# Six-stage transformer kernel: attention biases on GpSimd, strip rows in fewer transfers, split first weights, new order

**Trace summary.** How to read it: one execution, slowest core, us unless ns; L and a number is a source line. 1 busy time by engine, 2 the same in 40 slices (tenths; PEclk the granted TensorE clock), 3 DMA queues, 4 the chain that set the end, 5 groups by cost and what they waited for, 6 DMA issues and landing times.

```text
span 1001.4 us, 22879 instructions
## 1 busy us (share of the span) xinstructions
PE 899.0 (90%) x8757; PEld 632.4 (63%) x8757; DVE 654.1 (65%) x1643; ACT 678.6 (68%) x1949; POOL 250.9 (25%) x481
## 2 busy tenths in 40 slices
PE   5998899997967597895899999999999999999996
PEld 5996669984755454453555557665755755577775
DVE  6767686668699765667587778773637645464642
ACT  4667796657542583566677787787797788874642
POOL 0000115000317033143314105532213311233232
PEclk9999999999978797799899999999999999999998
DMA  3000000002000103001010000101000100000000
GB/s 102 1 1 1 2 2 2 1 1 72 14 16 11 37 12 111 1 7 36 14 31 19 20 7 18 26 7 37 12 2 12 33 1 2 1 2 7 7 7 11
DMA packets 20668, 17.63 MB, mean 18 GB/s; under 512 B 11152, under 2 KB 19472, under 8 KB 19728
## 3 DMA queue, kind: packets, MB, share of 16 engines
q1 hardware_dynamic: 20560, 16.16, 5.7%
HBM read 12.75 MB, written 3.41 MB: 16 GB/s over the span
## 4 chain that ended last, share of the span: by engine, by line
PE 64%; DVE 16%; ACT 9%; SPq 3%; issue 3%; DMA 2%; POOL 2%; POOLq 0%; DVEq 0%; ACTq 0%
PE ps_T L931 12%; PE ps_T L949 7%; PE ps_T L966 6%; ACT scores L1209 6%; PE ps_T L1143 5%; PE ps_T L1131 5%; PE ps_T L1098 5%; PE ps_T L975 4%; PE ps_T L1076 3%; PE ps_T L1083 2%; DVE least L1468 2%; PE ps_T L946 2%; DVE k_by_head L1434 1%; ACT scores L1233 1%; PE ps_T L958 1%
## 5 line engine op out<-in xcount | busy, mean ns | idle before, releaser
L1275 POOL TENSOR_TENSOR statistics<-statistics,epsilon 128x1 f32<-128x1 f32 x128 | 29.6, 231 | 702.2 <-DVE statistics L1364 702.1
L1233 ACT ACTIVATE scores<-ps_T 128x512 f32<-128x512 f32 x256 | 135.8, 605 | 57.4 <-PE ps_T L1083 56.7
L1209 ACT ACTIVATE scores<-ps_T,least 128x128 f32<-128x128 f32 x512 | 138.8, 404 | 19.5 <-DVE least L1468 19.3
L1213 ACT COPY weightsT<-ps_T 128x512 f32<-128x512 f32 x192 | 105.9, 625 | 27.7 <-PE ps_T L966 27.6
L966 PE MATMUL ps_T<-weights,scores 128*128 128x128 f32 x768 | 111.2, 284 | 8.8 <-ACT scores L1209 6.9
L1434 DVE TENSOR_TENSOR k_by_head<-kT,weights 128x512 f32<-128x512 f32 x96 | 65.8, 699 | 80.5 <-PE ps_T L949 39.3
L949 PE MATMUL ps_T<-k_by_head,qT 64*128 64x512 f32 x384 | 110.1, 651 | 1.2 <-DVE positions L1552 0.6
L966 PEld LDWEIGHTS ps_T<-weights,scores 128*128 128x128 f32 x768 | 87.7, 145 | 30.4 <-issue 16.8
L1199 ACT COPY positions<-ps_T 128x512 f32<-128x512 f32 x128 | 74.9, 585 | 46.1 <-PE ps_T L931 46.1
L1209 ACT ACTIVATE scores<-scores,least 128x128 f32<-128x128 f32 x256 | 79.2, 397 | 9.7 <-DVE least L1468 9.2
L1468 DVE TENSOR_REDUCE least<-ps_T 128x4 f32<-128x512 f32 x128 | 81.5, 679 | 6.3 <-PE ps_T L949 4.0
(11 more groups left out here) (219 smaller groups left out, 1746.8 us busy)
## 6 DMA issues: line engine op xcount, KB each, us to landing
positions<-q_rows SPq DMA_DIRECT2D x72, 32.0 KB
positions<-in_experts SPq DMA_DIRECT2D x1, 2048.0 KB, 8.1
q_rows<-positions SPq DMA_DIRECT2D x32, 48.0 KB, 2.1
positions<-k_rows SPq DMA_DIRECT2D x48, 32.0 KB
positions<-in_weights SPq DMA_DIRECT2D x1, 1271.5 KB, 6.0
x<-in_x SPq DMA_DIRECT2D x8, 128.0 KB, 4.5
positions<-in_ctx SPq DMA_DIRECT2D x8, 128.0 KB, 2.2
positions<-in_mask SPq DMA_DIRECT2D x8, 128.0 KB, 2.5
```

The lines of the kernel that those rows point to most:

```text
L1209: ins = A(dst[:, S * x:S * x + S], src[:, S * x:S * x + S], ACT.Exp, scale=-1.0, bias=least[:, n, 4 * bank + x:4 * bank + x + 1])
L1213: ins = nc.scalar.copy(ET[:, slot["ET", (s, i[0])], 512 * i[1]:512 * i[1] + 512], o[:])
L1233: ins = A(Sb[:, slot["S", (s, i)], 512 * b:512 * b + 512], o[:], ACT.Exp)
```

**Starting point.**

| | before |
|---|---|
| Median of 3 runs | 1004.63 us (1002.16 to 1007.41) |
| Profiled execution, its own time | 1003.18 us |
| Its span | 1001.4 us |
| TensorE matmul busy | 899.0 us (90%) |
| VectorE busy | 654.1 us (65%) |
| ScalarE busy | 678.6 us (68%) |
| GpSimd busy | 250.9 us (25%) |
| Chain that ended last, by engine | TensorE 64%, VectorE 16%, ScalarE 9%, SyncE's queue 3%, transfers 2%, GpSimd 2% |
| TensorE busy from 300 to 450 us | 119.85 us of 150, granted clock 0.85 |
| TensorE busy from 600 to 900 us | 294.56 us of 300, granted clock 1.00 |
| GpSimd's normalisation of one 128x128 block (L1283) | 849 ns mean, 96 times |
| Mean granted TensorE clock | 0.954 |

**Computes.**

```python
x = layernorm(x + L0_attn(x))        # L: softmax(QK + c2p + p2c) V, then ctx @ Wo.T + bo
x = layernorm(x + L0_xattn(x, ctx_1024, ctx_1024))                      # R
x = layernorm(x + L0_ffn(x))                                            # F
x = layernorm(x + L1_attn(x))        # A, below
x = layernorm(x + L1_xattn(ctx_1024, ctx_1024, x, mask))                # X: ..., out @ Wo.T + bo
x = layernorm(x + L1_ffn(x))         # M: x = ln(x + mha(x)); E: x = ln(x + moe(x))

def L1_attn(x):                      # h = 64 channels, each a head of width 1
    q, k, v = split(einsum('bnc,fc->bnf', x, w_qkv))
    dots = einsum('bhid,bhjd->bhij', q, k) / 8
    attn = softmax(where(causal, dots, -inf))
    return einsum('bnh,ch->bnc', einsum('bhij,bhjd->bhid', attn, v), w_out)
```

**Modification.**

- **Strips.** Each of the 9 rows of queries and of keys is stored to DRAM in its final place (repeats are written by a broadcast source), 3 stores for queries and 3 for keys in place of 4 and 2. One load then brings the 9 rows of one group of channels: 8 loads in place of 18. The rows of ones are copied to DRAM once at the start. The stores of keys are a step of their own.
- **First weights.** The first set is reordered and comes in two transfers, with four blocks of x between them. First steps wait for the first part only.
- **Looser wait.** Stage R no longer waits for the second set of weights on TensorE as a whole.
- **Biases.** For L and X the bias (in L with the value bias through the output weights) is spread over 128 partitions once by setup matmuls, GpSimd adds it to the block of x after its transpose, and the projection is one matmul.
- **Order.** Some assumed costs and the tables `SKEW`, `HASTE` and `EARLY` are new, so that the order of steps on every engine is another.

```diff
-PAIRS = [(0, 0), (1, 0), (2, 0), (0, 1), (1, 1), (0, 2)]
-ROWS = len(PAIRS) + 3
+
+
+QUERIES = [(0, 6), (6, 2), (8, 1)]
+KEYS = [(0, 3, 0), (6, 2, 1), (8, 1, 2)]
+ROWS = 9
+LOADS = 16 * 2 * RG
...
-FIRST = [("WqT", D), ("WkT", D), ("WvT", D), ("WpkT", D), ("WpqT", D), ("rel", D), ("WoT", D),
-         ("bq", 1), ("bk", 1), ("bpk", 1), ("bpq", 1), ("bvc", 1), ("bo", D),
-         ("ident", D), ("anti", D), ("hmask", H), ("kmask", 8), ("ones", D), ("turnmask", QD * RG), ("smask", 4)]
+FIRST = [("ident", D), ("WqT", D), ("rel", D), ("WpkT", D), ("bq", 1), ("bpk", 1), ("hmask", H),
+         ("WkT", D), ("anti", D), ("WpqT", D), ("WvT", D), ("WoT", D), ("bk", 1), ("bpq", 1), ("bvc", 1), ("bo", D),
+         ("kmask", 8), ("ones", D), ("turnmask", QD * RG), ("smask", 4)]
...
-SKEW = 21.6
...
+SKEW = 32.7
+HASTE = [-131.5, -29, 11.3, -165, -568.1, -146, 345.8]
...
+            if s != "M":
+                biased[s, j] = [add("POOL", s, "xb", j, 0.5, ("PE", s, "xT", j), *biased[s])]
+            out(s, j, 0.54 if s == "M" else 0.3, n, until_o=True)
 
...
-        qpart, kpart = (part(3 * m // 2).bitcast(BF16).rearrange("p (s f) -> p s f", s=3) for m in (n, S))
+        qpart, kpart = (part(3 * m // 2).bitcast(BF16) for m in (n, S))
+
+        qsplits, qparts = qpart.rearrange("p (n x) -> p n x", n=6), qpart.rearrange("p (m s x) -> p s m x", m=2, s=3)
+        kpart = kpart.rearrange("p (s x) -> p s x", s=3)
...
-            sp.dma_start(wt1[:], t["weights1"]).then_inc(loaded1, 16)
+
+            n0 = c1["WkT"][0]
+            sp.dma_start(wt1[:, 0:n0], t["weights1"][:, 0:n0]).then_inc(loaded0, 16)
             for p in range(4):
                 sp.dma_start(X[:, 2 * p:2 * p + 2, :], rows("x", p)).then_inc(x_loaded[p], 16)
+            sp.dma_start(wt1[:, n0:n1], t["weights1"][:, n0:n1]).then_inc(loaded1, 16)
             sp.dma_start(raw, t["raw"]).then_inc(loaded3, 16)
             for p in range(4, NP):
                 sp.dma_start(X[:, 2 * p:2 * p + 2, :], rows("x", p)).then_inc(x_loaded[p], 16)
             sp.dma_start(cb[:], t["consts_bf16"]).then_inc(loadedb, 16)
+
+            for h in range(2):
+                sp.dma_start(t["k_rows"][h][3:6], t["ones_rows"]).then_inc(ones_stored, 16)
...
+                elif k == "kst":
+                    h = p % 2
+                    rows_of = t["k_rows"][h].rearrange("n g x -> g n x")
+                    if p > 1:
+
+                        sp.wait_ge(qk_rows_loaded[h], LOADS * (p // 2))
+                    for due in sigs["ksplit_ready"].due(sp, ("A", "ks", p)):
+                        sp.wait_ge(*due)
+                    for row, n, split in KEYS:
+                        sp.dma_start(rows_of[:, row:row + n], kpart[:, split:split + 1].to_broadcast([128, n, S])).then_inc(k_stored, 16)
                 else:
                     h = p % 2
-                    q, k = t["q_rows"][h], t["k_rows"][h]
+                    rows_of = t["q_rows"][h].rearrange("n g x -> g n x")
+                    for due in sigs["qsplit_ready"].due(sp, ("A", "qs", p)):
+                        sp.wait_ge(*due)
+                    for row, n in QUERIES:
+                        sp.dma_start(rows_of[:, row:row + n], qsplits[:, 0:n]).then_inc(q_stored, 16)
 
                     if p > 1:
                         for due in T.filled(sp, ("A", "dots", (16 * (p - 1) - 1, 1))):
                             sp.wait_ge(*due)
                     for due in sigs["x_ready"].due(sp, ("L", "ln", OCT + 4), ("L", "ln", OCT + 5)):
                         sp.wait_ge(*due)
-
-                    for due in sigs["ksplit_ready"].due(sp, ("A", "ks", p)):
-                        sp.wait_ge(*due)
-                    for j in range(2):
-                        sp.dma_start(k.rearrange("s c (j x) -> j c s x", j=2)[j], kpart[C * j:C * j + C]).then_inc(split_stored, 16)
-                    for due in sigs["qsplit_ready"].due(sp, ("A", "qs", p)):
-                        sp.wait_ge(*due)
-                    for j in range(2):
-                        for m in range(2):
-                            sp.dma_start(q[:, C * m:C * m + C].rearrange("s c (j x) -> j c s x", j=2)[j],
-                                         qpart[C * j:C * j + C, :, S * m:S * m + S]).then_inc(split_stored, 16)
-                    passed[0] += 96
-                    sp.wait_ge(split_stored, passed[0])
-                    q = q.rearrange("s (r c) f -> r s (c f)", c=CR)
-                    k = k.rearrange("s (r c) f -> r s (c f)", c=CR)
-                    for row, (a, b) in enumerate(PAIRS):
-                        sp.dma_start(QR[h][row:128:32], q[0:RG, a]).then_inc(qk_rows_loaded[h], 16)
-                        sp.dma_start(KR[h][row:128:32], k[:, b]).then_inc(qk_rows_loaded[h], 16)
-                    for a in range(3):
-                        row = len(PAIRS) + a
-                        sp.dma_start(QR[h][row:128:32], q[RG:2 * RG, a]).then_inc(qk_rows_loaded[h], 16)
-                        sp.dma_start(KR[h][row:128:32], t["ones_rows"]).then_inc(qk_rows_loaded[h], 16)
+                    if not p:
+                        sp.wait_ge(ones_stored, 32)
+                    for rows_of, dst, sem_, n in ((t["k_rows"][h], KR[h], k_stored, 48 * (p + 1)), (t["q_rows"][h], QR[h], q_stored, 48 * (p + 1))):
+                        sp.wait_ge(sem_, n)
+                        src = rows_of.rearrange("n (j r c) x -> r n j (c x)", j=2, r=RG)
+                        for r in range(RG):
+                            sp.dma_start(dst[32 * r:32 * r + ROWS].rearrange("n (j f) -> n j f", j=2), src[r]).then_inc(qk_rows_loaded[h], 16)
...
-                    pe.wait_ge(loaded1, 16)
+                    pe.wait_ge(loaded0, 16)
+                    if k != "rel" and k != "pos" or i:
+                        pe.wait_ge(loaded1, 16)
...
-                        if i == 0:
+                        if i != 1:
                             pe.wait_ge(loaded2, 16)
-                        last = mm(o[0:1, 0:D], lhsT=w("bvc" if i else "M_bvc"), rhs=w("WoT" if i else "M_oT"), start=True, stop=True)
+                        if i == 2:
+                            last = mm(o[:, 0:D], lhsT=w("ones"), rhs=w("X_bo"), start=True, stop=True)
+                        elif i:
+                            mm(o[:, 0:D], lhsT=w("bvc").to_broadcast([D, 128]), rhs=w("WoT"), start=True, stop=False)
+                            last = mm(o[:, 0:D], lhsT=w("ones"), rhs=w("bo"), start=False, stop=True)
+                        else:
+                            last = mm(o[0:1, 0:D], lhsT=w("M_bvc"), rhs=w("M_oT"), start=True, stop=True)
                     else:
...
-                if s in "RAXME" and not loads2:
+                if s in "AXME" and not loads2:
...
-                            pe.wait_ge(loaded1, 16)
+                            pe.wait_ge(loaded0, 16)
...
+                        if s == "L" and k == "k":
+                            pe.wait_ge(loaded1, 16)
...
-                        if s != "X":
-                            for due in T.taken(pe, ("setup", "bo", int(s == "L"))):
+                        last = mm(o[:, 0:D], lhsT=x, rhs=w(wnames[s][3]), start=True, stop=s != "M")
+                        if s == "M":
+                            for due in T.taken(pe, ("setup", "bo", 0)):
                                 pe.wait_ge(*due)
-                        mm(o[:, 0:D], lhsT=x, rhs=w(wnames[s][3]), start=True, stop=False)
-                        last = mm(o[:, 0:D], lhsT=w("ones"), rhs=w(wnames[s][4]), start=False, stop=True)
+                            last = mm(o[:, 0:D], lhsT=w("ones"), rhs=w("M_bo"), start=False, stop=True)
...
-                            pe.wait_ge(qk_rows_loaded[p % 2], 16 * 2 * ROWS * (p // 2 + 1))
+                            pe.wait_ge(qk_rows_loaded[p % 2], LOADS * (p // 2 + 1))
...
-                                r, f = 32 * strip, 2 * S * (c + n) + S * (i // US % 2)
+                                r, f = 32 * strip, S * (CR * (i // US % 2) + c + n)
...
+                elif k == "xb":
+
+                    if s == "L":
+                        pool.wait_ge(x_loaded[i // 2], 16)
+                    for due in T.filled(pool, (s, "xT", i)):
+                        pool.wait_ge(*due)
+                    for due in T.taken(pool, ("setup", "bo", 1 if s == "L" else 2)):
+                        pool.wait_ge(*due)
+                    nc.gpsimd.tensor_tensor(X[:, i, :], X[:, i, :], w(wnames[s][4]), ALU.add).then_inc(sigs["biased"].next(step), 1)
...
-                        if i == 0:
+                        if i:
+
+                            v.tensor_copy(w("bo" if i == 1 else "X_bo"), o[:, 0:D]).then_inc(T.free_of(step), 1)
+                        else:
                             dve.wait_ge(loaded2, 16)
-                        row = w("bo" if i else "M_bo", 1)
-                        v.tensor_tensor(row, o[0:1, 0:D], row, ALU.add).then_inc(T.free_of(step), 1)
+                            row = w("M_bo", 1)
...
```

(99 more changed lines are left out.)

**After the run.** Change in run time: -3.9%.

| | before | after |
|---|---|---|
| Median | 1003.39 us (999.9 to 1007.41, 4 runs) | 964.95 us (959.23 to 968.95, 4 runs) |
| Ratio, 95% interval | | 0.9611 [0.9547, 0.9676] |
| Profiled execution: span | 1001.4 us | 967.1 us |
| TensorE matmul busy | 899.0 us (90%) | 898.4 us (93%) |
| Rest of the span, TensorE idle | 102.4 us | 68.7 us |

The kernel is 38 us faster. Span less busy time is TensorE's idle time, and it fell by 33.7 us of the 34.3 us between the two traces. The busy time stayed, although 32 bias matmuls are gone.

What follows compares the result with a forecast made beforehand. The prediction took TensorE, busy for 90% of the span, to bound the kernel. Bias 8, start 2 and strip waits 6 made 16 us, plus 2 us of clock: 986 us predicted, range 973 to 999.

Steps and rivals of the forecast that it cites:

- 8 us of bias matmuls: Output projections of first and context attention: dropping 32 bias-row matmuls of 0.275 us frees TensorE 8.8 us, counted as 8.
- 2 us at the start: TensorE starts after 6.5 us, when all first weights and x are there; a smaller first transfer saves about 2 us.
- 6 us of strip waits: Masked attention over single channels: three waits of 20.2 us shrink by 4 us each, 12 us, of which 6 count.
- 2 us of clock: Fuller stretches of TensorE, where the granted clock was 0.85, give 2 us.
- the halving: Of 12 us off three strip waits, TensorE waits in part for quantisation or normalisation instead, so 6 us count.
- The rival in which GpSimd's additions open gaps: Additions ahead of normalisations TensorE waits for open gaps over 20 us: about 1012 us; slower by over 0.5% had 0.04.
- the 26 I reckoned with: GpSimd's 32 bias additions at about 0.8 us each: about 26 us on an engine 25% busy.
- the 4.5 us that I had reckoned with: Strip gather: eight transfers need about 4.5 us, some 5 us less than the 18 before.

**Why the direction was right and the size was wrong.**

The forecast was 986 us, from 8 us of bias matmuls, 2 us at the start, 6 us of strip waits and 2 us of clock. The kernel took 964.95 us, 21 us less.

- **What makes it faster.** The main cause is the shorter way of the strips (8 loads in place of 18, final layout written by the stores, and the stores of keys and queries issued ahead of the wait that the loads still need). With this part alone put back the kernel took 987.25 us, ratio to before 0.980 in place of 0.961, and TensorE's waits for strips rose from 3.7 to 22.2 us. That is about 20 of the 38 us.
- **The term of the sum that failed: strips, 6 us.** I reckoned that 8 loads in place of 18 save 5 us at one gather, that the stores give back 1, that three waits then save 12 of their 20.2 us, and that half of this is lost to other waits. Each step was off. The loads saved only 2 us: from the first load to TensorE's start it took 12.5 us before and 10.6 us after, because each load takes longer to issue and the last one longer to land. The stores gave nothing back but saved 2 us at the third gather of the changed kernel and 5.8 us at the first, where they used to be issued only after a wait for stage L's normalisation. So 4 us was near what the third gather saved (18.3 us with the old strips, 14.5 us without), but for the wrong reason, and too little for the first one (18.4 us from the end of that wait to TensorE's start before, 10.6 us after). And the halving failed: with the old order of steps and all new mechanisms the strip waits that the profile names came to 1.5 us, 18.7 us less, TensorE's idle time in all fell by 22.1 us, and the time was 971.95 us. The waits went nearly in full, and hardly anything took their place.
- **A wait that I did not price: 5.1 us.** Before, TensorE stood still from 245.2 to 250.3 us on a wait for the whole second set of weights, which its next step did not need. The change narrows this wait, and I had read its line in the list of TensorE's waits only as "issue". Putting it back together with the single first transfer gave 970.75 us, 4 to 6 us more (the intervals overlap), and an idle stretch of 5.1 us ahead of stage R in that trace.
- **The start: 2 us, too high.** 6.5 us of waiting became 3.6 and 1.8 us, 1.1 us less, and the second part is a wait for the second transfer of first weights. With the single first transfer back and the new order kept it was 5.1 us, and TensorE had been busy as long by 150 us. So the little that was gained came with the new order, in which setup matmuls that need no x go first; the split of the transfer shows no gain.
- **The bias: 8 us, too high as far as can be seen.** With the 32 bias matmuls back on TensorE the kernel took 966.55 us, ratio 0.961, the same as without. TensorE's busy time was 899.0 us before and 898.4 us after, though 8.8 us of matmuls are gone: other matmuls show longer records, such as the gate projection of stage F (499 against 622 ns). By span times mean granted clock 2 to 7 us of it could be there; the interval of the comparison (about 8 us to either side) does not settle it. The rival in which GpSimd's additions open gaps did not show: GpSimd's busy time rose by 12.6 us, not by the 26 I reckoned with; the 32 additions took 17.5 us, 652 or 466 ns each.
- **The order: not priced, 6 to 9 us.** Alone, with all mechanisms undone, it gave 995.9 us (ratio 0.991). With all mechanisms in, going back to the old order cost 6 us (ratio 0.967 in place of 0.961), where the intervals overlap.
- **The clock: 2 us expected from fuller stretches.** From 300 to 450 us the granted clock was 0.85 before and 0.83 after, though TensorE was busy for 133.54 us in place of 119.85 us. The gain in clock was elsewhere: from 150 to 300 us it was 0.94 before and 0.98 after, and 0.95 with the wait ahead of stage R put back. That wait left the clock at 0.50 until about 4 us after its end.

Strips about 20, order 6 to 9, the wait ahead of stage R about 4, start and bias about 0: 30 to 33 of the 38 us. The rest is within the uncertainty of the comparisons or belongs to parts that help each other; it stays open.

**What to carry to other kernels.**

Where every engine runs a fixed list, price a chain of store, landing and load by the whole time from its first issue to the first use, and count what is taken off it in full for each exposed wait; halve it only for a wait that can be named from the trace. Ask of each link whether it has to stand behind the wait that it stands behind: a store that needs no room can go ahead of the wait for room. Read every idle stretch of the bottleneck that the profile calls "issue" against the transfers that were under way: it may be a wait that is wider than what the next step needs. For a term of the size of the clock's own spread, such as the bias here, span times mean granted clock is a second reading beside the time, between kernels whose waits are alike.

**What the runs showed of the hardware.**

- Issue time on SyncE's queue does not go with the number of transfers alone, nor with their bytes. An old strip load (4 rows, 32 KB) took 0.48 to 0.61 us to issue, a new one (9 rows in two parts, 72 KB) 0.74 to 0.96 us, and the one transfer of 2048 KB 0.43 us. So from the first start to the end of the last, 18 loads took 9.5 to 9.8 us and 8 took 6.2 to 7.3 us, not the 4.5 us that I had reckoned with. The last load of the first gather landed 4.82 us after its issue, against 3.21 us before.
- The stores of the query splits to DRAM landed about 2.1 us after the last of them was issued, with four stores from 64 partitions: 2.10 us at the first gather before, 2.08 us there with the old strips put back. The Trainium skill, "DMA: Bandwidth & Descriptors", section "Anatomy of one DMA — SWDGE (gpsimd) path", puts the fixed cost of a transfer that GpSimd issues at about 2.0 us, most of it the receipt of the last write. The 2.08 and 2.10 us here, on SyncE's queue, are close to that; which part of them is the receipt no trace here shows.
- A wait can cost more than its length. In the kernel before, TensorE stood still for 5.1 us up to 250.3 us; its granted clock was 0.84 from 246 to 248 us and 0.50 from 248 to 254 us, though it was busy for 3.7 us of the last four, and 0.99 from 254 to 260 us. Around the first strips no such cost can be put down to the wait for them: the clock was 0.50 from 335 to 345 us with the old strips back (8.8 us of wait, ended at 332.05 us), and also from 320 to 340 us in the changed kernel (1.4 us of wait).
- The spread between runs of the changed kernel is almost all granted clock. Four runs had spans of 967.1, 965.0, 961.2 and 957.4 us at mean clocks of 0.959, 0.962, 0.965 and 0.969: the product is 927.4 to 928.3 us in all four. In eleven runs of the kernel before it is 955.9 to 960.7 us. It is not as steady in every kernel: 935.2 to 941.1 us with the old strips put back, 937.4 to 945.3 us with the old order. By this product the change is worth 30 us, the strips 7 to 14 and the order 9 to 18, which is another division than that of the times. But the mean clock is taken over idle stretches too (0.50 from 325 to 330 us with the old strips back, where TensorE did nothing), so the product counts a wait at less than its length, and cannot divide the gain between kernels with different waits.
